# A decoder layer on eight cores: quantisation codes in quarters, and the scale of the third normalisation moved behind the gate and up products

### What is the reference?

```python
x = x + attention(layernorm(x), Wq, Wk, Wv, Wo)          # 32 heads of 32, rotary positions
# the quantised product with the context, K = N = 1024
def fake_quant(v, s, z):
    return (clip(round(v / s + z), 0, 255) - z) * s
x = x + fake_quant(layernorm(x), s1, z1) @ fake_quant(ctx, s2, z2)
# feed-forward, hidden width 2752, each weight with a rank-16 addition
def matmul_lora(v, w, a, b):
    return v @ w.T + (v @ a.T) @ b.T
h = silu(matmul_lora(n, gate_w, gate_a, gate_b)) * matmul_lora(n, up_w, up_a, up_b)   # n = layernorm(x)
x = x + matmul_lora(h, down_w, down_a, down_b)
```

### What does the change do?

- The codes are made in four quarters of 256 columns. ScalarE scales and shifts with a rectifier, which is the lower clamp; VectorE does the upper clamp and adds the rounding constant in one instruction, in float32. TensorE transposes these 32-bit values, and ScalarE takes the rounding constant off while it copies them to SBUF as bf16. The bf16 identity and the tile `code` are gone.
- TensorE mixes the transposes of later quarters with product matmuls of earlier ones; the row sums come after the product. The copy of the second column sum to SBUF comes after the codes on ScalarE.
- The third normalisation only subtracts the mean ahead of the transposes (`centre`), while ScalarE takes the square root. Its reciprocal root is applied later, as the scale of the silu and in the product that makes `hid`.
- On VectorE the low part of the rank-16 inputs (`a_lo`), the row-sum term and one weight quarter come after the low part of `x3T`, and the first `hidden` comes two weight chunks earlier. ScalarE's load of the silu table comes after the copies to `x3T_hi`. The idle matmuls behind the product are 38, not 65.

```diff
 NSLOT = 44
-WARM = (140, 20, 65)
+WARM = (140, 20, 38)
 def at_slot(i, lag):
...
     rope_k, at_rope_k = mem.new("rope_k_sb", [P, 2, SEQ], F32)
-    code = mem.over(at_rope_k, "code", [P, D], BF16)
     q1T = mem.over(at_rope_k + 2 * D, "q1T", [P, NK, P], BF16)
     tab, _ = mem.new("tab_sb", [P, P + 2 * HD + 2 * KC * HD], F32)
-    ident_b, _ = mem.new("ident_b", [P, P], BF16)
     ones, _ = mem.new("ones", [P, P], BF16)
...
     code_affine, code_scaled, coded = sem("code_affine"), sem("code_scaled"), sem("coded")
-    code_turned, q1_out = sem("code_turned"), [sem("q1_out0"), sem("q1_out1")]
+    code_turned, q1_out = sem("code_turned"), sem("q1_out")
     row_done, prod_done = sem("row_done"), sem("prod_done")
+    x3_scaled = sem("x3_scaled")
     x3_turned, x3_hi_made, x3_lo_made = sem("x3_turned"), sem("x3_hi_made"), sem("x3_lo_made")
...
             keep_warm(WARM[1], 2)
-            for h in range(2):
-                pe.wait_ge(coded, h + 1)
-                for k in range(KCH):
-                    last = pe.transpose(bank[6 + h][:, :].bitcast(BF16)[:, k * P:(k + 1) * P],
-                                        code[:, (KCH * h + k) * P:(KCH * h + k + 1) * P], ident_b[:, :])
+            def turn_codes(i):
+                pe.wait_ge(coded, i + 1)
+                wait(pe, q1_out, i - 1)
+                for k in range(2 * i, 2 * i + 2):
+                    last = pe.transpose(bank[6 + i % 2][:, k % 2 * P:(k % 2 + 1) * P], xn[:, k * P:(k + 1) * P], ident)
                 last.then_inc(code_turned, 1)
-            for h in range(2):
-                for half in range(2):
-                    if h == 0:
-                        pe.wait_ge(q1_out[half], 1)
-                    if (h, half) == (0, 1):
-                        for k in range(NK):
-                            last = pe.matmul(bank[6][:, 0:2], q1T[:, k, :], ones[:, 0:2], start=(k == 0), stop=(k == NK - 1))
-                        last.then_inc(row_done, 1)
-                    for k in range(KCH * half, KCH * (half + 1)):
-                        last = pe.matmul(bank[C_BANK[h]][:, :], q1T[:, k, :], q2[:, k, h * HALF:(h + 1) * HALF],
-                                         start=(k == 0), stop=(k == NK - 1))
-                last.then_inc(prod_done, 1)
+            def code_product(i, h):
+                pe.wait_ge(q1_out, i + 1)
+                for k in range(2 * i, 2 * i + 2):
+                    last = pe.matmul(bank[C_BANK[h]][:, :], q1T[:, k, :], q2[:, k, h * HALF:(h + 1) * HALF],
+                                     start=(k == 0), stop=(k == NK - 1))
+                if i == 3:
+                    last.then_inc(prod_done, 1)
+            turn_codes(0)
+            turn_codes(1)
+            code_product(0, 0)
+            turn_codes(2)
+            code_product(0, 1)
+            turn_codes(3)
+            code_product(1, 0)
+            code_product(2, 0)
+            code_product(3, 0)
+            for i in range(1, 4):
+                code_product(i, 1)
+            for k in range(NK):
+                last = pe.matmul(bank[6][:, 0:2], q1T[:, k, :], ones[:, 0:2], start=(k == 0), stop=(k == NK - 1))
+            last.then_inc(row_done, 1)
             keep_warm(WARM[2], 7)
...
             normalise(3)
-            act.wait_ge(tab_loaded, 16)
-            nc.scalar.activation(ident_b[:, :], ident, ACT.Copy)
             x_high(2)
...
             root(3, KC)
-            for h in range(2):
+            def column_copy(h):
                 act.wait_ge(col_done, h + 1)
                 nc.scalar.activation(colsum[:, h * HALF:(h + 1) * HALF], bank[SUM_BANK[h]][:, :], ACT.Copy).then_inc(col_made, 1)
+            column_copy(0)
+            def code_scale(i):
+                cols = slice(i % 2 * HALF // 2, (i % 2 + 1) * HALF // 2)
+                nc.scalar.activation(xn[:, i * HALF // 2:(i + 1) * HALF // 2], bank[Y_BANK[i // 2]][:, cols], ACT.Relu,
+                                     scale=CSC, bias=CBI).then_inc(code_scaled, 1)
+            def code_out(i):
+                act.wait_ge(code_turned, i + 1)
+                nc.scalar.activation(q1T[:, 2 * i:2 * i + 2, :],
+                                     bank[6 + i % 2][:, 0:2 * P].rearrange("p (k t) -> p k t", k=2),
+                                     ACT.Identity, bias=unround[:, :]).then_inc(q1_out, 1)
             act.wait_ge(code_affine, 1)
-            cols = slice(HALF, D)
-            nc.scalar.activation(xn[:, cols], bank[Y_BANK[1]][:, :], ACT.Identity, scale=CSC, bias=CBI).then_inc(code_scaled, 1)
-            act.wait_ge(code_turned, 1)
-            nc.scalar.activation(q1T[:, 0:KCH, :], bank[6][:, :].bitcast(BF16)[:, 0:HALF].rearrange("p (k t) -> p k t", k=KCH),
-                                 ACT.Copy).then_inc(q1_out[0], 1)
+            code_scale(0)
+            code_scale(1)
+            code_scale(2)
+            code_out(0)
+            code_scale(3)
+            code_out(1)
+            code_out(2)
+            code_out(3)
+            column_copy(1)
             act.wait_ge(a_loaded, 16)
...
             root(4, KC + 1)
-            nc.scalar.activation(warm[:, 0:1], warm[:, 1:2], ACT.Silu)
             for h in range(2):
                                      bank[4 + h][:, :].rearrange("p (k t) -> p k t", k=KCH), ACT.Copy).then_inc(x3_hi_made, 1)
+            nc.scalar.activation(warm[:, 0:1], warm[:, 1:2], ACT.Silu)
             lora_high(0)
...
                 n = block_width(b)
-                nc.scalar.activation(sil[:, 0:n], bank[gate_bank(b)][:, 0:n], ACT.Silu).then_inc(sil_made, 1)
+                if b == 0:
+                    act.wait_ge(x3_scaled, 1)
+                nc.scalar.activation(sil[:, 0:n], bank[gate_bank(b)][:, 0:n], ACT.Silu,
+                                     scale=rstd[:, KC + 1:KC + 2]).then_inc(sil_made, 1)
             def hidden_high(b):
...
                 return nc.vector.bn_stats(stats[:, n, h, :], src[:, h * HALF:(h + 1) * HALF])
-            def norm_root(k, n, m=1, factor=1.0):
+            def norm_root(k, n, m=1, factor=1.0, meanwhile=None):
                 at = slice(n, n + m)
...
                 dve.wait_ge(ln_var, k)
+                if meanwhile:
+                    meanwhile()
                 nc.vector.tensor_scalar(shift[:, at], mv[:, at, 0], -1.0, None, ALU.mult)
...
                                             ALU.subtract, ALU.mult).then_inc(ln_x[0], 1)
+            def centre(n, dst, src):
+                for h in range(2):
+                    cols = slice(h * HALF, (h + 1) * HALF)
+                    nc.vector.tensor_scalar(dst[:, cols], src[:, cols], mv[:, n, 0:1], None,
+                                            ALU.subtract).then_inc(ln_x[0], 1)
             def x_low(t):
...
                                            op0=ALU.mult, op1=ALU.add).then_inc(code_affine, 1)
-            for h in range(2):
-                cols = slice(h * HALF, (h + 1) * HALF)
-                if h == 0:
-                    dve.wait_ge(code_affine, 1)
-                    link(nc.vector.tensor_scalar(xn[:, cols], bank[Y_BANK[0]][:, :], CSC, CBI, ALU.mult, ALU.add))
-                else:
-                    dve.wait_ge(code_scaled, 1)
-                link(nc.vector.tensor_scalar(xn[:, cols], xn[:, cols], 0.0, QMAX, ALU.max, ALU.min))
-                nc.vector.tensor_scalar(code[:, cols], xn[:, cols], ROUND, ROUND + QMID,
-                                        ALU.add, ALU.subtract).then_inc(coded, 1)
+            for i in range(4):
+                cols = slice(i * HALF // 2, (i + 1) * HALF // 2)
+                dve.wait_ge(code_scaled, i + 1)
+                nc.vector.tensor_scalar(xn[:, cols], xn[:, cols], QMAX, ROUND, ALU.min, ALU.add).then_inc(coded, 1)
             for h in range(2):
                 dve.wait_ge(col_made, h + 1)
-                if h == 1:
-                    dve.wait_ge(code_turned, 2)
-                    nc.vector.tensor_copy(q1T[:, KCH:NK, :],
-                                          bank[7][:, :].bitcast(BF16)[:, 0:HALF].rearrange("p (k t) -> p k t", k=KCH)
-                                          ).then_inc(q1_out[1], 1)
                 ins = nc.vector.scalar_tensor_tensor(out=xres[:, cols], in0=colsum[:, cols], scalar=S12D1, in1=bank[Y_BANK[h]][:, :],
             link(ins)
-            dve.wait_ge(ga_hi, 1)
-            nc.vector.tensor_tensor(a_lo[:, :, :], a_raw[:, :, :], a_hi[:, :, :].bitcast(F32),
-                                    ALU.subtract).then_inc(ga_lo, 1)
             for h in range(2):
...
             link(ins)
-            norm_root(4, n3)
-            link(norm_step(n3, rstd[:, n3:n3 + 1]))
-            normalise(n3, xn, xres)
-            dve.wait_ge(row_done, 1)
-            link(nc.vector.tensor_scalar(KDD, bank[6][:, 0:1], D2, KDD, ALU.mult, ALU.add))
-            link(nc.vector.tensor_scalar(KDD, KDD, S12, None, ALU.mult))
-            split_low_quarter(NATT + 2, 2)
+            norm_root(4, n3, meanwhile=lambda: centre(n3, xn, xres))
```

(17 more changed lines are left out.)

### What did one profiled run look like?

The page is one execution under the profiler, slowest core; times in us unless marked ns, Lnnn a source line. Parts: engine busy times, 40 slices in busy tenths (PEclk is TensorE's granted clock), DMA queues, the critical chain, the costliest instruction groups (busy, mean ns, idle before and its releaser), DMA issues.

```text
span 292.4 us, 4756 instructions; the slowest of 8 cores (291.2 to 292.4 us)
## 1 busy us (share of the span) xinstructions
PE 279.6 (96%) x1825; PEld 231.1 (79%) x1825; DVE 240.4 (82%) x351; ACT 192.8 (66%) x270; POOL 54.4 (19%) x38
## 2 busy tenths in 40 slices
PE   8998999999998999999999898999999999999993
PEld 8877888888876887887877655887898888989992
DVE  3676898874688999999899789999898998987812
ACT  2534956768948748867789655775878867776510
POOL 0091082023111110954770000000000000000000
PEclk9999999999999999999999999999999999999997
DMA  6989459593874012039069999969999999980002
GB/s 155 310 292 324 176 184 287 178 251 110 219 284 143 2 30 115 1 124 267 7 170 304 338 325 337 338 184 268 327 331 295 375 328 309 332 289 3 0 0 74
DMA packets 16662, 61.29 MB, mean 210 GB/s; under 512 B 1440, under 2 KB 6240, under 8 KB 12544
## 3 DMA queue, kind: packets, MB, share of 16 engines
q1 hardware_dynamic: 16640, 60.99, 65.3%
HBM read 60.46 MB, written 0.52 MB: 209 GB/s over the span
## 4 chain that ended last, share of the span: by engine, by line
PE 69%; DVE 16%; DMA 8%; issue 2%; SPq 2%; POOL 1%; ACT 1%; DVEq 0%; ACTq 0%
PE bank L510 31%; PE bank L549 13%; PE bank L825 11%; DMA xtile<-x 4%; PE bank L590 4%; DMA a_raw<-gu_a 4%; PE bank L607 3%; DVE ext_lo L1171 2%; PE bank L580 2%; PE bank L629 2%; DVE base_lo L1171 1%; DVE neg_max L1288 1%; DVE pT_lo L1293 1%; SPq L452 1%; DVE ext_lo L1179 1%
## 5 line engine op out<-in xcount | busy, mean ns | idle before, releaser
L1171 DVE TENSOR_TENSOR ext_lo<-ext_raw,w_hi 128x2048 fp32r<-128x2048 f32 (+2 forms) x19 | 42.5, 2242 | 5.4 <-ACT w_hi L897 5.2
L897 ACT ACTIVATE w_hi<-base_raw 128x2048 fp32r<-128x2048 f32 (+1 forms) x20 | 38.3, 1922 | 11.4 <-DMA base_raw<-watt 5.4
L1171 DVE TENSOR_TENSOR base_lo<-base_raw,w_hi 128x2048 fp32r<-128x2048 f32 (+1 forms) x18 | 41.1, 2292 | 4.9 <-ACT w_hi L897 4.5
L897 ACT ACTIVATE w_hi<-ext_raw 128x2048 fp32r<-128x2048 f32 (+2 forms) x19 | 35.7, 1879 | 6.7 <-PE bank L792 3.7
L959 ACT ACTIVATE prob<-bank,neg_max 128x512 f32<-128x512 f32 x32 | 22.1, 691 | 10.2 <-DVE neg_max L1288 10.2
L510 PE MATMUL bank<-w_hi,x3T_hi 128*128 128x512 f32 (+1 forms) x88 | 24.0, 394 | 0.3 <-ACT x3T_hi L1066 0.3
L1293 DVE SCALAR_TENSOR_TENSOR pT_lo<-bank,pT_hi 128x512 f16<-128x512 f32 x32 | 21.9, 685 | 2.5 <-ACT pT_hi L965 2.2
L510 PE MATMUL bank<-w_hi,x3T_lo 128*128 128x512 f32 (+1 forms) x88 | 23.5, 388 | 0.0
L510 PE MATMUL bank<-w_hi,xT_hi 128*128 128x512 f32 x80 | 22.0, 397 | 0.6 <-ACT w_hi L897 0.4
L965 ACT ACTIVATE pT_hi<-bank 128x512 f16<-128x512 f32 x32 | 19.1, 598 | 4.5 <-PE bank L590 4.3
L510 PE MATMUL bank<-w_hi,xT_lo 128*128 128x512 f32 x80 | 21.8, 394 | 0.0
(11 more groups left out here) (190 smaller groups left out, 618.2 us busy)
## 6 DMA issues: line engine op xcount, KB each, us to landing
base_raw<-watt SPq DMA_DIRECT2D x12, 1024.0 KB, 9.0
ext_raw<-wgu SPq DMA_DIRECT2D x12, 1024.0 KB, 11.3
base_raw<-wgu SPq DMA_DIRECT2D x8, 1024.0 KB, 12.3
ext_raw<-wdown SPq DMA_DIRECT2D x7, 1040.0 KB, 13.9
base_raw<-wdown SPq DMA_DIRECT2D x4, 1040.0 KB, 13.0
c_raw<-ctx SPq DMA_DIRECT2D x8, 512.0 KB, 7.8
base_raw<-watt SPq DMA_DIRECT2D x8, 512.0 KB, 7.9
gb_raw<-gu_b SPq DMA_DIRECT2D x5, 384.0 KB, 10.9
```

The lines of the kernel that those rows point to most:

```text
L897: nc.scalar.activation(w_hi[:, c % NW, 0:width(c)], raw(c)[:, 0:width(c)], ACT.Copy).then_inc(w_hi_made, 1)
L1171: nc.vector.tensor_tensor(low(c)[:, 0:n], raw(c)[:, 0:n], w_hi[:, c % NW, 0:n].bitcast(F32), ALU.subtract).then_inc(low_made["V"], 1)
```

### How long did it take before?

| | |
|---|---|
| median of 3 runs | 296.1 us (294.57 to 310.55) |
| the profiled execution | 294.27 us, span of its slowest core 292.4 us |
| spans of the 8 cores | 291.2 to 292.4 us |
| TensorE, matmuls busy | 279.6 us (96%) |
| VectorE busy | 240.4 us (82%) |
| ScalarE busy | 192.8 us (66%) |
| GpSimd busy | 54.4 us (19%) |
| TensorE busy, 172 to 176, 176 to 180, 180 to 184, 184 to 188 us | 4.00, 2.97, 4.00, 3.62 us of 4 |
| granted TensorE clock in these four stretches | 1.00 of full speed |
| HBM read | 60.46 MB, 209 GB/s over the span |

### What happened to the run time?

New time over old: 0.9921, so faster.

The changed kernel takes 292.77 us (median of 6 runs, 292.20 to 293.04), the kernel before 295.34 us beside it. The ratio is 0.9921, 95% interval 0.9905 to 0.9937: 0.8% faster, about 2.3 us (1.9 to 2.8).

What follows compares the result with a forecast made beforehand. One dependent chain, residual sum to first FFN matmul, was taken to set the time, with TensorE hardly waiting behind it. Gains of 0.4 + 1.3 + 0.4 = 2.1 us from some 295.0 us gave 292.9 us, range 290.5 to 296.0 us.

Steps and rivals of the forecast that it cites:

- The stretch that counts: From residual sum to first FFN matmul: one dependent chain sets the time; behind it TensorE hardly waits, 0.49 us.
- Normalisation: Third normalisation: centring can start with the square root, at 183.41 and not 184.71 us; 1.3 us gained, the surest term.
- Codes in quarters, and `a_lo` taken from VectorE's queue: Ahead of the third statistics: quarters start the product earlier, the 0.96 us `a_lo` leaves VectorE's queue; 0.4 us gained.
- The first hidden product: FFN: moved ahead of two weight splits of about 2 us each, most of TensorE's 0.49 us wait goes; 0.4 us.
- The strongest way to slower, the clock: Ahead of the third normalisation's transposes: TensorE idle about a microsecond, its clock may fall; 297.5 us; slower by over 2%: 0.03.
- the prediction's price of 4.6 us: Cost if TensorE's clock falls to the lower level: twenty gate matmuls at 0.46 us instead of 0.23 us.

### Why was the prediction right in its total and wrong in two of its terms?

The kernel became 0.8% faster (ratio 0.9921; the medians are 295.34 and 292.77 us) mainly because the third normalisation no longer waits for its reciprocal root ahead of the transposes: with that step alone put back, and the idle matmuls fitted to it, the first gate matmul came 1.17 us later and the kernel lost half of its gain (ratio 0.9962). The second part is the first hidden product (silu of the gate times up), which VectorE now makes ahead of two weight splits: the transposes of the first hidden block come 0.73 us sooner behind the gate. The codes, which are most of the diff, gave 0.13 us at the gate.

- **The stretch that counts.** The prediction let the whole feed-forward part move with its first matmul, as TensorE hardly waits there. That holds from the first hidden transposes on: to the last matmul it is 84.0 us before and after, so the 2.2 us gained ahead of them reached the end. It does not hold between the gate and these transposes. There the chain of the kernel before runs through VectorE's queue, two weight splits (1.96 and 2.27 us of it) and then the hidden product, and the short wait on TensorE was only what this queue had in excess. With the hidden product alone put back behind the splits, the gate came 1.48 us earlier than in the kernel before and the hidden transposes 0.58 us later. So the 1.3 us of the normalisation hung on moving the hidden product too, which the prediction counted as 0.4 us of its own.
- **Normalisation, predicted 1.3 us because the mean can be taken off while ScalarE takes the root.** The mechanism and the size were right. The old order put back cost 1.17 us, and about 0.2 us more went with a wait of 0.22 us between the reciprocal and the next small step, which the kernel before has while ScalarE loads the silu table, and which is gone with the table loaded later. That the table load causes this wait is argued, not shown by itself. The gain also needs the shorter row of idle matmuls: with 65 of them in place of 38 the transposes wait, and 0.71 us of it are lost at the gate.
- **Codes in quarters, and `a_lo` taken from VectorE's queue, predicted 0.4 us.** This term was too large: 0.12 us at the third statistics. The product does end 0.69 us earlier. (Its matmuls start 0.216 us apart; the prediction's 0.23 us, 2.75 / 12, counts the modelled end of the last one with them.) But the second column copy was put behind all the small code steps on ScalarE, VectorE waits 1.12 us for it, and in VectorE's queue that wait stands ahead of both halves of the product. With the copy one step earlier the gate came 0.33 us sooner. The prediction named this copy, and failed where it still counted 0.4 us with `a_lo` moved: with the old codes and `a_lo` moved the statistics were aggregated at 11.26 us, in the kernel before at 11.25. On six cores VectorE had only filled with `a_lo` a time in which it would have waited for the product; on the two cores where the transfer of the rank-16 inputs, from which `a_lo` is made, came late, the move took away 0.2 and 0.3 us.
- **The first hidden product, predicted 0.4 us.** That the wait goes was right, the size too small: 0.73 us. The profile's wait of 0.49 us counts from the modelled end of the last matmul. The starts tell more: before, 1.59 us lay between the start of the last four gate and up matmuls and the transposes, after, 0.94 us, which is 0.65 us less. The other 0.08 us builds up ahead of these matmuls; what makes it stays open. And the move was a condition, not an extra: the change also loads VectorE with `a_lo` and a weight quarter behind the gate, and with the hidden product at its old place the kernel took 297.3 us, slower than before, 1.3 to 1.6 us of it on six cores by a fall of TensorE's clock.
- **The strongest way to slower, the clock.** It did not come: with 38 idle matmuls TensorE stood idle for 0.58 us, and the granted clock stayed at 1.00. The mechanism is real. With none it stood idle for 2.73 us, the clock fell to 0.51, and the hidden transposes came 1.26 us later in the median; the prediction's price of 4.6 us took twenty gate matmuls at the lower level, and here some three to eleven ran at it. At the lower level the gate matmuls of 512 columns started 0.43 us apart, at the full one 0.23 us. The Trainium skill ("TensorE: Matmul & The Clock Gate", section "Wait — 56ns, not 53.3ns?") has 426.7 ns and 215.7 ns for back-to-back matmuls of 512 columns. The trace agrees at the lower level, and at the full one for the bfloat16 product matmuls (0.216 us); this kernel's float32 matmuls are some 7% slower than that.

The two errors of size have opposite signs, 0.3 us each, so the total of 292.9 us was near the measured one by luck as well as by reason.

### What carries over to other kernels?

When a chain is shortened, look for what its user waits for next: in an engine that works in order, a small copy that has been moved behind the new steps can take most of the gain back, as the second column copy did here (0.33 of 0.46 us). A factor that is the same for a whole row can be applied behind a linear step, which takes its computation off the path. What is gained reaches the end only if the next stretch follows: here VectorE's queue had to be reordered behind the gate, or the kernel would have become slower. And when idle matmuls hold TensorE's clock, their number has to be fitted again after every change of the wait that they fill: too many cost 0.7 us here, none 1.3 us.

### What did the runs show of the hardware that had not been expected?

An idle stretch of only 2.6 to 2.7 us lowered the granted clock of TensorE, but not always: with the hidden product late it fell on six of eight cores after a wait of 2.56 to 2.65 us, and on cores 2 and 3 it stayed at 1.00 after 2.63 and 2.65 us. With no idle matmuls behind the product, after 2.7 us idle, the hidden transposes came late on all eight cores, by 1.2 to 2.5 us. An idle stretch of 0.58 us left the clock at 1.00. The fall did not always show at once: on one core eight transposes still ran at the full rate behind the idle stretch (1.09 us), and only the matmuls behind them at half of it, 0.43 us apart.
